# Order of the middle-piece copy on ScalarE in one pass of a graph network kernel

### Which function is being tuned?

```python
# third layer: weighted messages, maximum over each node's edges
msg = inputs[src] * timestamp
h = jax.ops.segment_max(msg, dst, num_segments=inputs.shape[0])
return h @ W.T + b
...
# fourth layer: message network; its relu part is evaluated in the pass above
w = jax.nn.relu(edgefeats @ fnet_w1 + fnet_b1) @ fnet_w2 + fnet_b2
W = w.reshape(-1, nc, nc)
for _ in range(NREPEATS):
    xj = hx[edge_src]
    m = jnp.einsum('ei,eio->eo', xj, W)
    agg = jax.ops.segment_sum(m, edge_dst, num_segments=n_nodes) * inv_deg[:, None]
    hx = _gru_cell(agg, hx, gru_w_ih, gru_w_hh, gru_b_ih, gru_b_hh)
```

### Which lines change?

ACT's copy of a batch's middle piece moves from the start of the following batch's list to the batch's own list, after the second relu and its store and ahead of the squares and the one-hot matrix of the next batch. The step numbers follow: the middle piece is now the fourth ACT step of batch k and not the first of k + 1. The waits on DVE are for the same piece; the first batch's dummy copy is gone.

```diff
-        MID7, RELU0, HIGH7, RELU1 = 1, 2, 3, 4
+        RELU0, HIGH7, RELU1, MID7 = 1, 2, 3, 4
...
             def maxima(k):
                 h = k % 2
-                middle(7, k, 1 - h)
                 act.wait_ge(ten[7].sem, ten[7].at(k, F0))
                 act_fn(rst[:, 0:CH], ps[0:32, 7, :], ACT.Relu, bias=w["fb1"][:, :]).then_inc(scl[7].sem, 1)
                 act.wait_ge(ten[7].sem, ten[7].at(k, OUT7))
...
                 act_fn(rst[:, CH:HE], ps[0:32, 7, :], ACT.Relu, bias=w["fb1"][:, :]).then_inc(scl[7].sem, 1)
                 act.wait_ge(scl[7].sem, scl[7].at(k, RELU1))
                 act.dma_start(rT[:, ds(k * HE, HE)], rst).then_inc(r_out, 16)
+                middle(7, k + 1, h)
                 squares(7, k + 1, 1 - h, rel_last)
                 act.wait_ge(ten[7].sem, ten[7].at(k, SEG7))
                 one_hot(7, k + 1, 1 - h)
...
             for k in range(NB):
                 maxima(k)
-            middle(7, NB, 1)
             join(7)
...
             def lower(p, k, h):
 
-                dve.wait_ge(scl[p].sem, scl[p].at(k + 1, MID7 if p == 7 else MID8))
+                dve.wait_ge(scl[p].sem, scl[p].at(k, MID7) if p == 7 else scl[p].at(k + 1, MID8))
                 tt(piece_of[h][2], sc[h][:, :, :], piece_of[h][1], ALU.subtract).then_inc(vec[p].sem, 1)
...
             def no_lower(p):
-                dve.wait_ge(scl[p].sem, scl[p].at(0, MID7 if p == 7 else MID8))
+                if p > 7:
+                    dve.wait_ge(scl[p].sem, scl[p].at(0, MID8))
                 nc.vector.memset(piece_of[1][2], 0.0).then_inc(vec[p].sem, 1)
```

### Where does the old version spend its time?

One profiled execution on the slowest core, in us unless ns is written; L12 is line 12 of the kernel. 1 busy time (PEld: TensorE's weight loads), 2 busy tenths in 40 slices (PEclk: granted clock), 3 DMA queues, 4 the chain that ended last, 5 costly groups with the idle time before them and its releaser, 6 DMA issues.

```text
span 13255.0 us, 186126 instructions
## 1 busy us (share of the span) xinstructions
PE 8828.2 (67%) x58268; PEld 6210.6 (47%) x58268; DVE 5798.5 (44%) x9300; ACT 4092.5 (31%) x11609; POOL 6733.6 (51%) x6521
## 2 busy tenths in 40 slices
PE   1899999946899973878787834554555435555556
PEld 0455666623776751444444424444444334444444
DVE  2677999923222221434443414343343333433434
ACT  4344444411001001444444413333333223333333
POOL 1577888850000005766676445555555355555552
PEclk9899999965888865555555556666666666666666
DMA  8333333305875781111111100000000000000000
GB/s 319 106 89 102 104 105 104 104 11 222 303 274 219 273 332 35 32 32 32 31 33 32 30 13 16 16 16 16 16 16 16 13 13 16 16 16 16 16 16 14
DMA packets 859620, 1055.32 MB, mean 80 GB/s; under 512 B 287592, under 2 KB 732824, under 8 KB 858734
## 3 DMA queue, kind: packets, MB, share of 16 engines
q1 hardware_dynamic: 626332, 957.02, 21.0%
q0 software_dynamic: 208512, 43.95, 3.5%
q10 hardware_dynamic: 24146, 45.73, 1.3%
HBM read 912.27 MB, written 132.91 MB: 79 GB/s over the span
## 4 chain that ended last, share of the span: by engine, by line
PE 56%; issue 20%; another core or an unknown queue 7%; ACT 6%; DVE 4%; DMA 3%; SPq 3%; ACTq 1%; POOL 0%; DVEq 0%; POOLq 0%
PE ps L622 15%; PE ps L719 12%; PE ps L917 9%; PE ps L798 7%; ACT arena L1162 3%; DMA arena<-adj 3%; PE ps L677 3%; PE ps L888 3%; PE ps L736 2%; SPq L509 2%; PE ps L684 1%; PE ps L883 1%; ACT spare L1196 1%; PE ps L779 1%
## 5 line engine op out<-in xcount | busy, mean ns | idle before, releaser
L576 POOL DMA_INDIRECT arena<-tab,x_all x4848 | 4744.2, 979 | 5424.9 <-DMA tab<-stage 2302.0
L622 PE MATMUL ps<-arena,acc 128*112 128x128 bf16 x14616 | 2154.5, 337 | 3189.3 <-issue 2622.8
L622 PEld LDWEIGHTS ps<-arena,acc 128*112 x14616 | 1991.2, 167 | 3778.0 <-issue 3734.3
L594 POOL DMA_INDIRECT adj<-acc x1616 | 1935.5, 1198 | 655.4 <-issue 481.6
L917 PE MATMUL ps<-w_w2b,arena 64*128 64x256 f32 x6464 | 1264.6, 553 | 33.2 <-issue 27.1
L798 PE MATMUL ps<-arena 128*128 128x192 bf16 (+1 forms) x16464 | 1169.9, 234 | 164.4 <-DMA arena<-adj 163.9
L1769 DVE TENSOR_TENSOR arena<-ps,arena 128x512 f32<-128x512 f32 x808 | 520.0, 685 | 1721.2 <-remote 994.4
L1769 DVE TENSOR_TENSOR dinv<-ps,arena 128x512 f32<-128x512 f32 x808 | 520.1, 685 | 1637.6 <-remote 960.5
L798 PEld LDWEIGHTS ps<-arena 128*128 128x128 bf16 x16464 | 1121.6, 103 | 220.8 <-DMA arena<-adj 191.0
L984 ACT ACTIVATE wide<-ps,not_all 128x256 bf16<-128x256 f32 x1616 | 739.5, 483 | 1328.9 <-PE ps L684 1161.7
L917 PEld LDWEIGHTS ps<-w_w2b,arena 64*128 64x128 f32 x6464 | 903.3, 288 | 250.1 <-issue 37.7
(11 more groups left out here) (284 smaller groups left out, 10725.6 us busy)
## 6 DMA issues: line engine op xcount, KB each, us to landing
arena<-adj SPq DMA_DIRECT2D x588, 896.0 KB, 6.8
arena<-rels SPq DMA_DIRECT2D x202, 512.0 KB
arena<-tab SPq DMA_DIRECT2D x1616, 64.0 KB
adj<-zero SPq DMA_DIRECT2D x28, 3136.0 KB
arena<-tab,x_all POOLq DMA_INDIRECT x4848
arena<-rT SPq DMA_DIRECT2D x808, 64.0 KB
adj<-acc POOLq DMA_INDIRECT x1616
rT<-spare ACTq DMA_DIRECT2D x202, 128.0 KB
```

The source lines that it names most:

```text
L576: pool.indirect_dma_start(G[b][:, u, :], None, TABLE[PHASES[p]], bass.IndirectOffsetOnAxis(ap=idx[:, t:t + 1], axis=0)).then_inc(gathered[ ...
L594: pool.indirect_dma_start(adj_cells, bass.IndirectOffsetOnAxis(ap=pair[:, t, 0:1], axis=0), pair16[:, t, 2:3], None).then_inc(celled[g], 16)
L622: last = mm(sums[:, ds(outs[u], P)], padded[h][:, i, u, ds(rows[u], PK)], hot[h][:, u, :], start=False, stop=False)
```

### What were the times without the change?

| | us |
|---|---|
| median of 3 runs (13242.76 to 13256.05) | 13247.15 |
| the profiled execution | 13256.62 |
| its span in the profile | 13255.0 |

### What was predicted before the run?

The prediction took a ring of waits, 11.97 us per batch with no engine full, as the bound. Up to 402 us could go, 200 if half TensorE's gap stayed; it took 350 us off 13247 for 12895 us, range 12790 to 13050.

### Did it help?

Change in run time: +0.87%.

The changed kernel takes 13375.33 us (median of 12 runs, 13317.75 to 13458.6), the kernel before 13280.74 us (median of 12 runs, 13219.29 to 13320.4). The ratio is 1.0087, 95% interval 1.0061 to 1.0112: slower by 0.9%. The profiled execution took 13418.31 us, its span is 13416.5 us, 161.5 us more than before's.

The account below looks back on a forecast made before the run.

Parts of the forecast that it names:

- The local step: Message-network pass: moving the 0.29 us middle piece earlier lets segment matmuls wait only for f1; ring 11.97 to 9.98 us.
- the term of 1.99 us a batch: TensorE's idle time before the segment matmuls goes: up to 1.99 us per batch, 402 us by 202 batches.
- The prediction's rival: TensorE's register loads already fill the gap between f1 and segments; time stays about 13245 us; same given 0.05.
- GpSimd is the next limit: Gathers in this pass need 10.87 us per batch, 2196 us for 202 batches, so at most some 446 us can go.
- the ring of 16 gather slots: GpSimd's sixteen gather slots in this pass let its stalls overlap; no size of its own given.
- A rising clock: Granted clock rising as TensorE's gap closes would help little, because gathers then bound the pass; no size or chance given.

### Why was the prediction wrong: the gap closed, and GpSimd lost its pause?

**The local step was right.** A batch of this pass is a ring of waits between TensorE, ACT and DVE. The prediction said that the middle and lower pieces would be ready some 3 us earlier and that TensorE's 1.99 us of waiting would go, for a ring of 9.98 us in place of 11.97. With this pass's gathers left out beyond the first 16 batches, the changed order takes 9.21 us a batch and the old one 11.96; the kernels take 13331.96 and 13900.14 us (one run each). By itself the change is worth 568 us, more than the 402 us forecast: the term of 1.99 us a batch measured 2.75, partly because the 24 segment matmuls, too, became shorter (3.08 and not 3.54 us in an undisturbed batch). The prediction's rival, that TensorE's register loads already fill the gap, did not come true: in an undisturbed batch the segment matmuls start at 6810.85, while f1 ends at 6810.92.

**The step that failed** was "GpSimd is the next limit": the prediction took the gathers as a supply that could at worst pace the pass at 10.87 us a batch (it took 12.97), and said that the ring of 16 gather slots would let stalls overlap. GpSimd was no mere supply. While it gathers without a pause, TensorE's completions reach ACT, DVE and SyncE up to many microseconds after the end that the profile gives the work. In the kernel before, the 11.97 us ring left it a pause of 1.31 us behind its 10.72 us of gathers in nearly every batch, and the transposes ended 1 to 2 us behind it; only 9 of 200 high pieces (ACT's copy that waits for these transposes) were late, that is, began over 0.5 us after the transposes' end. The changed ring needs 9.2 to 9.4 us, less than the gathers. GpSimd falls behind, has free slots, runs through two batches of gathers without a pause (78 times in the pass), and the transposes that end in the second are seen up to 15 us late. Compute stands still, the slots fill, GpSimd pauses, one batch runs at 7.7 us, and it starts again. The slots do not overlap this stall; they are what lets GpSimd run on.

**The main cause of the measured outcome**, with its numbers: 98 of 200 high pieces late and 745 us of lateness in the changed kernel, 9 and 139 us before (52 us of that in the pass's opening burst, in which GpSimd fills the 16 empty slots). From the third batch on there are 199 intervals: the shorter ring takes 199 x (11.96 - 9.21) = 547 us away; what each kernel takes beyond its bare ring (the batch time with few gathers) grows from 2442.1 - 199 x 11.96 = 62 us to 2581.2 - 199 x 9.21 = 748 us, 686 us more. The balance is +139 us in the pass's steady part, of 161.5 us between the two profiled executions and 95 us between the medians; the other 22 us lie outside it (the pass itself began 28 us later), within the spread of the runs.

**It is the gathers, run without a pause, and not the new order.** With the old order untouched and two more gathers a batch, into memory that nothing reads, 92 of 200 high pieces were late, the mean was 18.16 us and the kernel took 15272.16 us where the kernel before took 14004.43 on the same chip. With the new order and few gathers none was late. With six of eight gathers 26 were. And with the new order, all gathers, and GpSimd made to wait until each batch's gathers have landed, the kernel took 0.9812 of the time before (interval 0.9768 to 0.9857): 12998.3 us. A supply limit cannot explain a gain from an added wait. Of the 239 us that this pass gained on the kernel before, 173 us lie in the opening burst; the kernel before with the same wait wasn't run, so how much of the gain the old order would give as well is open. With the middle piece between squares and one-hot, a bare ring of 10.75 us, as long as a batch of gathers, the kernel was 3.5% slower than before: the pause is gone there too. That the gathers cause the delay is shown; that the missing pause is the whole condition isn't, as with the added wait 142 of 200 high pieces were still late, though by less (566 us in all).

**The hint was in the trace before.** In 180 steady batches GpSimd's pause was missing eight times (0.30 to 0.46 us and not 1.31), and those are exactly the eight batches that took 17 to 22 us; and its first two batches took 112 and 88 us during the opening burst of gathers. The prediction spoke of stalls that the slots would let overlap, and didn't ask what the long ones had in common.

**A rising clock** was said to help little. The granted clock was 0.51 of full speed between 5300 and 7300 us in the changed kernel as in the one before, the lower of the two levels (1.2 GHz) nearly all the time. With the new order and the gathers left out it was 0.55, in a stretch in which TensorE was busy 1640.8 of 1700 us; some of its matmuls ran at the higher level there. It can explain only a part of the distance from 9.98 to 9.21 us, as an undisturbed batch of the changed kernel took 9.42 us at a granted clock of 0.50.

**What stays open.** What carries the delay is not shown. The late end was 2.05 us after the last gather of a run in one case and 3.0 us in another, but in the changed kernel 62 of 98 arrived in the middle of a run. Why less than half of the saving hurts more than all of it (14.67 against 12.97 us a batch) and why a rest of 1.7 us only bounds the delay wasn't settled, nor how much of the delay is a late true end of TensorE's work. No kernel with the gathers' transfers but another issuer was tried. The Trainium skill, in "DMA: Bandwidth & Descriptors", section "SWDGE vs HWDGE vs iDMA", says that for DMAs issued from GpSimd its cores compute the descriptors and append them to rings in SBUF. No run here shows whether this writing, or the transfers, or the completion counts of the gathers stand in TensorE's way.

### What carries over to other kernels?

Before shortening a ring, compare its new length with the back-to-back time of GpSimd's DMA issue beside it: if GpSimd's idle time would vanish, ask what that idle time protected, and look in the trace before for the few iterations in which it was missing. A wait that ends long after the work it waits for, and whose releaser the profile can't name, on several engines at the same instant, is a late completion and not a busy engine. Try pacing the gathers with a wait on their own landing: it cost GpSimd about 1.8 us a batch, and this kernel, with the new order, became 1.9% faster than the kernel before.

### What did the runs show of the hardware?

- With GpSimd's indirect DMAs back to back (0.94 us and 0.30 us of issue each) for over 9 us, the end of TensorE's transposes was seen late in 310 of 310 batches, by up to 16.6 us beyond the opening burst; with at most 3 us of it in 6 of 598. With a rest of about 1.8 us behind each eight of them it was still late in 142 of 200, by up to 11.4 us.
- In the pass's opening burst of such gathers TensorE's transposes, which waited for nothing, started 2.80 us apart; elsewhere 0.21 us.
- ACT's and SyncE's waits on TensorE ended together (6818.52 and 6818.60 us), the trace's record of TensorE's own counter has the late times as well, and ACT's completions reached DVE within 0.04 us, so the delay is on TensorE's side and not on that of one waiting engine.
